# An attention loop bound by TensorE: shift and values moved into the projections' block, maxima two pairs ahead, and x split inside the loop

## The edit

- Maxima are made two pairs ahead of the scores (before: one), and q and k three pairs ahead (before: two), with four buffers for q and k instead of three.
- The transposes of the shift and the value tile move from the second half to the first, in front of the projections; their PSUM banks change.
- Four of the first eight value tiles come between the first maxima, the other four in the first four pairs.
- The x of batches 2 to 7 is split in the attention loop on GpSimd, into a ring of three, instead of in the expert stage.
- The transposes of y go to `m_ps`.

```diff
-                    if b >= 12 and b % 2 == 0 and (b - 12) // 2 < 3 * NPAIR:
+                    if b >= 12 and b % 2 == 0 and (b - 12) // 2 < 2 * NPAIR + 2:
                         casts(pool, (b - 12) // 2)
...
-        q_ps, k_ps, v_ps, shift_ps, wo_ps, yT_ps = st_ps[:, 2], g_ps[:], st_ps[:, 2], st_ps[:, 3], st_ps[:, 3], st_ps[:, 0]
+        q_ps, k_ps, v_ps, shift_ps, wo_ps, yT_ps = st_ps[:, 2], g_ps[:], st_ps[:, 1], st_ps[:, 0], st_ps[:, 3], m_ps[:, 0]
...
+        def pe_first_values(pe, i):
+            below(pe, v_ready, i - 1)
+            values(st_ps[:, i % 2], i).then_inc(v_mm, 1)
...
         def pe_half(pe, p, h):
-            if pair_ok(p + 1):
+            if pair_ok(p + 2):
...
-                pe_maxima(pe, p + 1, s)
+                pe_maxima(pe, p + 2, s)
+                if p == -2:
+                    pe_first_values(pe, s)
...
+            if h == 0 and pair_ok(p + 1):
...
+                below(pe, exp_done, i + 1)
+                pe.wait_ge(max_done, 4 * p + 8)
+                for qt in range(QT):
+                    last = nc.tensor.transpose(shift_ps[:, qt * P:qt * P + P], nmax[:, (p + 1) % 2, qt], t.ident[:])
+                last.then_inc(shift_mm, 1)
+            if h == 0 and pair_ok(p) and pair_ok(p + NPAIR):
+                if p % NPAIR == 0 and p > 0:
+                    pe.wait_ge(x_split, p // NPAIR * 2)
+                pe.wait_ge(exp_done, i + 1)
+                values(v_ps, p + NPAIR).then_inc(v_mm, 1)
...
-            if h == 0 and pair_ok(p + 2):
+            if h == 0 and pair_ok(p + 3):
...
-                project(k_ps, p + 2, 1).then_inc(k_mm, 1)
+                project(k_ps, p + 3, 1).then_inc(k_mm, 1)
...
-            if h == 1 and pair_ok(p + 1):
-                below(pe, exp_done, i + 2)
-                below(pe, y_added, (p - 2) // 2)
-                pe.wait_ge(max_done, 4 * p + 8)
-                for qt in range(QT):
-                    last = nc.tensor.transpose(shift_ps[:, qt * P:qt * P + P], nmax[:, (p + 1) % 2, qt], t.ident[:])
-                last.then_inc(shift_mm, 1)
-            if h == 1 and pair_ok(p) and pair_ok(p + NPAIR):
-                values(v_ps, p + NPAIR).then_inc(v_mm, 1)
+            if h == 0 and 0 <= p < 4:
+                pe.wait_ge(exp_done, i + 2)
+                values(wo_ps, p + 4).then_inc(v_mm, 1)
...
         def dve_half(dve, p, h):
-            if pair_ok(p + 1):
-                dve_maxima(dve, p + 1, 2 * h)
+            if pair_ok(p + 2):
+                dve_maxima(dve, p + 2, 2 * h)
             if h == 0 and p % 2 == 1 and pair_ok(p - 2):
                 dve_reciprocal(dve, (p - 3) // 2, 1)
...
+            b = p // NPAIR + 2
+            if h == 0 and 0 <= p and b < B and p % NPAIR in (1, 4):
+                xh, xl = x_parts(b)
+                if p % NPAIR == 1:
+                    below(pool, k_mm, NPAIR * (b - 2))
+                    nc.gpsimd.tensor_copy(xh, t.yacc[:, b * N:b * N + N]).then_inc(x_split, 1)
+                else:
+                    pool.wait_ge(x_split, 2 * b - 3)
+                    nc.gpsimd.tensor_tensor(xl, t.yacc[:, b * N:b * N + N], xh, ALU.subtract).then_inc(x_split, 1)
```

More of the change, by code:

```diff
@@ L639, in sem @@
             return ctx.enter_context(nc.semaphore(name))
-        q_hi, q_lo = sb("q_hi", [P, 3, N], F32R), sb("q_lo", [P, 3, N], F32R)
-        k_hi, k_lo = sb("k_hi", [P, 3, N], F32R), sb("k_lo", [P, 3, N], F32R)
+        q_hi, q_lo = sb("q_hi", [P, 4, N], F32R), sb("q_lo", [P, 4, N], F32R)
+        k_hi, k_lo = sb("k_hi", [P, 4, N], F32R), sb("k_lo", [P, 4, N], F32R)
         v_sb = sb("v_sb", [P, 3, QT, N])
@@ L658, in attention @@
         o_ps, g_ps = psum("o_ps", [P, N]), psum("g_ps", [P, N])
-        q_ps, k_ps, v_ps, shift_ps, wo_ps, yT_ps = st_ps[:, 2], g_ps[:], st_ps[:, 2], st_ps[:, 3], st_ps[:, 3], st_ps[:, 0]
-        consts_set, consts_ready = sem("consts_set"), sem("consts_ready")
+        q_ps, k_ps, v_ps, shift_ps, wo_ps, yT_ps = st_ps[:, 2], g_ps[:], st_ps[:, 1], st_ps[:, 0], st_ps[:, 3], m_ps[:, 0]
+        consts_set, consts_ready, x_split = sem("consts_set"), sem("consts_ready"), sem("x_split")
         q_mm, k_mm, v_mm, wo_mm = sem("q_mm"), sem("k_mm"), sem("v_mm"), sem("wo_mm")
@@ L694, in x_parts @@
         def x_parts(b):
-            return t.xs[:, b * 2 * N:b * 2 * N + N], t.xs[:, b * 2 * N + N:(b + 1) * 2 * N]
+            at = b % 3 * 2 * N
+            return t.xs[:, at:at + N], t.xs[:, at + N:at + 2 * N]
         def project(out, p, which):
@@ L704, in values @@
         def values(out, i):
-            b, half, c = i // 8, i // 4 % 2, i % 4
+            b, half, c = i // NPAIR, i // 4 % 2, i % 4
             xh, xl = (x[:, c * P:c * P + P] for x in x_parts(b))
@@ L713, in v_to, with v_count @@
             return v_sb[:, i // 4 % 3, i % 4]
+        def v_count(i):
+            return i + 1 if i < 4 or i > 11 else 2 * i - 2 if i < 8 else 2 * i - 11
         def pe_scores(pe, p, s):
-            b3, bank = p % 3, s % 2 * 2
+            b4, bank = p % 4, s % 2 * 2
             kc = slice(s * P, s * P + P)
@@ L719, in pe_scores @@
                 for head, rows in HEADS:
-                    nc.tensor.matmul(st_ps[:, bank + head], k[rows, b3, kc], q[rows, b3], start=n == 0, stop=False)
+                    nc.tensor.matmul(st_ps[:, bank + head], k[rows, b4, kc], q[rows, b4], start=n == 0, stop=False)
             if s == 0:
@@ L729, in pe_maxima @@
             for head, rows in HEADS:
-                last = nc.tensor.matmul(m_ps[:, head], q_hi[rows, p % 3, qt * P:qt * P + P], k_hi[rows, p % 3], start=True, stop=True)
+                last = nc.tensor.matmul(m_ps[:, head], q_hi[rows, p % 4, qt * P:qt * P + P], k_hi[rows, p % 4], start=True, stop=True)
             last.then_inc(m_done, 1)
@@ L737, in pe_values_in @@
                 below(pe, o_copied, p)
-                pe.wait_ge(v_ready, p // 4 * 4 + 4)
+                pe.wait_ge(v_ready, v_count(p // 4 * 4 + 3))
             for head, rows in HEADS:
@@ L743, in pe_values_in @@
             last.then_inc(pv_done, 1)
+        def pe_first_values(pe, i):
+            below(pe, v_ready, i - 1)
+            values(st_ps[:, i % 2], i).then_inc(v_mm, 1)
         def pe_half(pe, p, h):
             s, i = 2 * h, 4 * p + 2 * h
-            if pair_ok(p + 1):
+            if pair_ok(p + 2):
                 if h == 0:
-                    pe.wait_ge(q_high, p + 2)
-                    pe.wait_ge(k_high, p + 2)
-                pe_maxima(pe, p + 1, s)
+                    pe.wait_ge(q_high, p + 3)
+                    pe.wait_ge(k_high, p + 3)
+                else:
+                    below(pe, y_copied, (p - 3) // NPAIR)
+                pe_maxima(pe, p + 2, s)
+                if p == -2:
+                    pe_first_values(pe, s)
             if pair_ok(p):
@@ L756, in pe_half @@
                     pe.wait_ge(k_low, p + 1)
+                else:
+                    pe.wait_ge(shift_ready, min(p + 2, PAIRS))
+                    pe.wait_ge(v_ready, v_count(min(p + NPAIR, PAIRS - 1)))
                 below(pe, exp_done, i - 1)
-                if h == 1:
-                    below(pe, y_copied, (p - 3) // NPAIR)
                 pe_scores(pe, p, s)
                 below(pe, exp_done, i)
[L762 to L765, removed]
+                pe.wait_ge(q_low, min(p + 3 + h, PAIRS))
+                if h == 1:
+                    if p < 4:
+                        pe.wait_ge(v_ready, v_count(p + 4))
                     below(pe, y_added, (p - 2) // 2)
                 pe_scores(pe, p, s + 1)
-            if pair_ok(p + 1):
-                pe_maxima(pe, p + 1, s + 1)
+            if pair_ok(p + 2):
+                pe_maxima(pe, p + 2, s + 1)
+                if p == -2:
+                    pe_first_values(pe, s + 1)
             for done in (i - 2, i - 1):
@@ L775, in pe_half @@
                 pe.wait_ge(e_added, 3 * p)
-                pe.wait_ge(k_low, min(p + 3, PAIRS))
+                pe.wait_ge(k_low, min(p + 4, PAIRS))
                 for n in range(4):
@@ L787, in pe_half @@
                 last.then_inc(sums_done, 1)
+            if h == 0 and pair_ok(p + 1):
+                if p == -1:
+                    pe.wait_ge(consts_ready, 1)
+                    pe.wait_ge(consts_set, 6)
+                    pe.wait_ge(v_ready, 4)
+                below(pe, exp_done, i + 1)
[8 more added lines that the diff above has]
+                values(v_ps, p + NPAIR).then_inc(v_mm, 1)
             b = finishing(p, 3)
@@ L791, in pe_half @@
                 pe.wait_ge(y_added, 4 * b + 4)
-                pe.wait_ge(exp_done, min(i + 1, 4 * PAIRS))
+                pe.wait_ge(max_done, min(4 * p + 10, 4 * PAIRS))
                 for qt in range(QT):
@@ L795, in pe_half @@
                 last.then_inc(yT_done, 1)
-            if h == 0 and pair_ok(p + 2):
+            if h == 0 and pair_ok(p + 3):
                 below(pe, exp_done, i + 2)
-                below(pe, q_low, p + 2)
```

(54 more changed lines are left out.)

## The program it belongs to

```
xn  = layernorm(x)                       # x: 8 x 512 x 128, float32
Q, K, V = xn @ W.T + b                   # 16 heads of 64
w   = softmax(Q K^T * scale * adaptive_scale)
y   = xn + (w V) @ Wo.T + bo
attn = layernorm(y) * gamma + beta
ffn  = sum over the 2 chosen of 8 experts of (silu(xn W1^T + b1) W2^T + b2)
out = x + attn + ffn
```

## Where the time went without the edit

| | |
|---|---|
| median of 3 runs | 1114.61 us (1113.82 to 1114.85) |
| the profiled execution | 1113.91 us, span 1112.0 us |
| TensorE busy | 1034.1 us, 93% |
| VectorE busy | 673.1 us, 61% |
| ScalarE busy | 630.7 us, 57% |
| GpSimd busy | 791.4 us, 71% |
| TensorE busy between 400 and 1000 us | 600.00 of 600 us |
| granted clock in that stretch | 1.00 |

### Its profile

One profiled execution on the slowest core, in us unless ns is written; L12 is line 12 of the kernel. 1 busy time (PEld: TensorE's weight loads), 2 busy tenths in 40 slices (PEclk: granted clock), 3 DMA queues, 4 the chain that ended last, 5 costly groups with the idle time before them and its releaser, 6 DMA issues. The chain is left out here.

```text
span 1112.0 us, 18199 instructions
## 1 busy us (share of the span) xinstructions
PE 1034.1 (93%) x6387; PEld 635.4 (57%) x6387; DVE 673.1 (61%) x871; ACT 630.7 (57%) x1141; POOL 791.4 (71%) x535
## 2 busy tenths in 40 slices
PE   4636899896999999999999999999999999999997
PEld 4536899794555555555555555555555555555554
DVE  7493355343566666666656656666666666656665
ACT  3734666563655556555665565556556555655562
POOL 0364688850677777777788777877887787688875
PEclk9968999998999999999999999999999999999999
DMA  7701122121011111112111111111111112111111
GB/s 228 190 1 37 53 68 66 49 65 36 6 25 24 24 25 27 27 32 50 27 25 43 25 25 24 45 25 24 25 43 27 27 32 51 27 25 43 25 24 43
DMA packets 56596, 46.95 MB, mean 42 GB/s; under 512 B 10992, under 2 KB 45120, under 8 KB 56512
## 3 DMA queue, kind: packets, MB, share of 16 engines
q1 hardware_dynamic: 52160, 36.91, 12.9%
q0 software_dynamic: 4352, 8.92, 3.2%
HBM read 20.64 MB, written 8.91 MB: 27 GB/s over the span
## 5 line engine op out<-in xcount | busy, mean ns | idle before, releaser
L916 DVE TENSOR_REDUCE nmax<-m_ps 128x2 f32<-128x1024 f32 x256 | 311.2, 1216 | 98.1 <-PE m_ps L730 97.3
L854 ACT ACTIVATE e_sb<-st_ps 128x1024 f32<-128x1024 f32 x256 | 248.8, 1023 | 132.1 <-PE st_ps L724 129.0
L1012 POOL TENSOR_TENSOR e_sum<-e_sum,e_sb 128x1024 f32<-128x1024 f32 x126 | 299.9, 2380 | 25.9 <-ACT e_sb L854 16.1
L741 PE MATMUL o_ps<-e_sb,v_sb 128*64 128x512 f32 x1024 | 247.9, 605 | 0.0
L1012 POOL TENSOR_TENSOR e_sum<-e_sb 128x1024 f32<-128x1024 f32 x63 | 150.6, 2390 | 46.0 <-ACT e_sb L854 45.2
L1038 POOL TENSOR_TENSOR o_sb<-o_sb,r_rows 128x512 f32<-128x512 f32 x62 | 78.2, 1283 | 121.2 <-DMA r_rows<-r_inv 121.2
L922 DVE RECIPROCAL r_inv<-g_ps 128x256 f32<-128x256 f32 x62 | 108.5, 1751 | 51.5 <-PE g_ps L778 51.5
L741 PEld LDWEIGHTS o_ps<-e_sb,v_sb 128*64 128x64 f32 x1024 | 62.2, 136 | 113.9 <-issue 74.3
L927 DVE SCALAR_TENSOR_TENSOR q_lo<-st_ps,bias_all,q_hi 128x512 fp32r<-128x512 f32 x64 | 48.0, 751 | 128.9 <-ACT q_hi L885 128.9
L730 PE MATMUL m_ps<-k_hi,q_hi 64*128 64x512 f32 x512 | 115.9, 448 | 3.7 <-DVE nmax L916 2.7
L551 POOL DMA_INDIRECT exp_x_blk<-xn_rows,slot_token x72 | 81.6, 1134 | 37.3 <-PE exp_x_ps L486 22.5
(11 more groups left out here) (214 smaller groups left out, 1661.2 us busy)
## 6 DMA issues: line engine op xcount, KB each, us to landing
r_rows<-r_inv SPq DMA_DIRECT2D x248, 64.0 KB, 2.0
y_rows<-exp_y_blk SPq DMA_DIRECT2D x36, 128.0 KB
pre_w_in<-in_w_v SPq DMA_DIRECT2D x16, 256.0 KB, 5.0
pre_xn<-in_x SPq DMA_DIRECT2D x4, 512.0 KB, 5.9
xn_rows<-pre_xn SPq DMA_DIRECT2D x4, 512.0 KB, 7.2
x_in<-in_x SPq DMA_DIRECT2D x8, 256.0 KB, 3.1
out<-out_sb SPq DMA_DIRECT2D x7, 256.0 KB, 2.6
exp_x_blk<-xn_rows,slot_token POOLq DMA_INDIRECT x72, 2.9
```

The costliest lines, as they stand in the source:

```text
L741: last = nc.tensor.matmul(o_ps[rows], v_sb[:, p // 4 % 3, kc, c0:c0 + HD], e_sb[:, i % 4, head], start=kc == 0, stop=kc == 3)
L854: nc.scalar.activation(e_sb[:, i % 4], st_ps[:, s % 2 * 2:s % 2 * 2 + 2], ACT.Exp).then_inc(exp_done, 1)
L916: nc.vector.tensor_reduce(nmax[:, p % 2, qt, 0:P:HD], m_ps[:], axis=AX.X, op=ALU.max, negate=True).then_inc(max_done, 1)
L1012: nc.gpsimd.tensor_tensor(e_sum[:, p % 4], first, e_sb[:, i % 4], ALU.add).then_inc(e_added, 1)
```

## Timing with the edit

Slower: a run takes 1.1% more time than it did.

The change made the kernel slower: 1125.95 us median (1125.61 to 1126.18) against 1114.21 us (1113.33 to 1114.85), a ratio of 1.0106 with a 95% interval of 1.0088 to 1.0123, or 11.7 us. The profiled execution has a span of 1124.3 us, against 1112.0.

What follows compares the result with a forecast made beforehand. TensorE was taken to set the time in the attention loop. The terms -7.3, -10, -1 and +28 summed to about +9 us, taken as +7.5 us: 1122 us, range 1110 to 1131 us, slower at 0.72.

Steps and rivals of the forecast that it cites:

- A wait of 0.9 us, 31 times, +28 us: Attention loop: without the moved block TensorE waits 0.9 us for VectorE's first maximum behind a reciprocal, some 31 times, +28 us.
- a little off: End of that wait in the loop: it might hide a switch of tiling, so about +9 us was taken as +7.5 us.
- The casts out of the expert stage, -7.3 us: Expert stage: six casts of x leave GpSimd, twelve blocks at 0.61 us give -7.3 us; waits in the loop take them.
- Joining the shift and the value tile to the projections, 0.15 us a pair, -10 us: Attention loop: one change of tiling drops out, 1.28 us becomes 1.13 us, about -10 us over 64 pairs.
- The start, -1 us: Start of the attention, reordered: put at -1 us.
- The other way that it named: Attention loop: reciprocal overlaps more (wait 0.3 us) or joined block saves more, about 1104 us; faster by over 0.2%: 0.2.

## Afterwards

### Why the prediction was right, and where its sum was off

The change made the kernel 11.7 us slower, and the main cause is one wait: on VectorE a reciprocal of the row sums stands in order ahead of a reduction whose buffer TensorE needs, and the block that had covered it (the transposes of the shift and a value tile) was moved away. TensorE's next matmul then starts 0.85 us late and the one after it 0.10 us more, once in two pairs, 30 times: 28.5 us. With VectorE's order alone altered, so that the reduction comes first, the changed kernel took 1105.3 us instead of 1125.95; with the reciprocal made 0.40 us shorter, the wait fell by 0.39 us and the time to 1116.33 us.

- **A wait of 0.9 us, 31 times, +28 us: right in mechanism and size.** It was read off the kernel before: the reduction ended 0.4 us ahead of TensorE's need, and 1.28 us of cover was to go. The trace after has 0.95 us, 30 times. The prediction took a little off because the end of the wait might hide a switch; it hid nothing, and the first start after it came 0.10 us late.
- **The casts out of the expert stage, -7.3 us: right.** Done alone on the kernel before they gave 7.4 us, and in the loop GpSimd had the room: TensorE stayed busy 100.00 of 100 us there. In the profile of the changed kernel the attention begins 6.6 us earlier.
- **Joining the shift and the value tile to the projections, 0.15 us a pair, -10 us: right in kind, too small.** With VectorE's order altered, so that the wait is gone, two pairs take 25.55 us instead of 25.98, so it is about 0.22 us a pair, some 14 us over 64 pairs. The prediction looked at the block alone, 1.28 us to become 1.13; it became 1.18, and a further 0.10 us is saved behind it, where the first projection now takes 0.24 us instead of 0.34. The Trainium skill, "TensorEngine Tiling (Array Packing)", section "Key Properties", states that changing the tiling mode drains TensorE. The trace is in line with it: where the tile shape changes from 128*128 to 64*128, the two starts around the change come at 0.33 and 0.34 us instead of 0.23, so that one change costs about 0.2 us.
- **The start, -1 us: wrong, +4.5 us up to the first row sums.** This is the term of the sum that was most mis-sized, and the prediction gave no rows for it. Of the 4.5 us, 1.3 are only order: the block of the third pair now stands ahead of these row sums and not behind them. Of the rest, about 2.1 us are the value tiles of the first three pairs, which moved into the loop at 0.70 us each; the fourth falls behind the first row sums and makes the first distance of row sums 0.7 us longer than the others. Put into a loop that TensorE bounds, work is not saved. About another 1 us is a net of other things. From the attention's first matmul to its first score it took 22.20 us (248.66 to 270.86) instead of 20.41 (255.24 to 275.65), although four value tiles fewer stand there: four more maxima, which wait for VectorE's reductions, and the projections of one more pair stand there too. In that stretch the granted clock was also low for longer: 0.50, the lower of its two levels (1.2 GHz), from 262 to 274 us, after waits of 0.53 to 1.32 us for one maximum after the other, with starts at 0.43 us; before, it was 0.66 from 267 to 272 and 0.71 from 272 to 277 us.
- **The end, not in the sum.** Maxima and projections run out one pair earlier, since they were begun one pair earlier. The last four distances of row sums are together 1.3 us shorter than before, where four plain ones would be 2.0 us longer, so 3.3 us come back (the last one is 21.97 us instead of 23.58). TensorE then reaches the last sums before GpSimd has added them and waits 1.6 us, and behind the last row sums it is 1.2 us more.

By the marks in the profiles, -6.6 for the casts, +4.5 at the start, +28.5 for the wait, -13 for the joined block (30 times 0.43), +0.7 for the fourth value tile, -3.3 and +1.2 at the end are +12.0 us, beside the 12.3 us by which the two spans differ. The stretch ahead of the attention alone varies by more than that rest: in the four profiles with fewer casts the attention began between 246.59 and 249.57 us.

The prediction's own terms, -7.3, -10, -1 and +28, add up to +9.7 us, from which it went down to 7.5. That this came within about 4 us of the 11.7 measured is partly luck, since the start that was missed (5.5 us) is offset in part by the joined block (4 us) and by the end (-3.3 and +1.2 us). The other way that it named, a reciprocal that overlaps more and a time of 1104 us, did not come: the wait had its full size at all 30 places.

What is not shown: the prices at the start and at the end come from the traces alone, and no run undid those parts by themselves.

### What to carry to other kernels

Before a block is moved on the engine that bounds the kernel, look at what the other engines do while it runs: the block is also time in which they get ready. Take the slack of each buffer that the bounding engine wants next (here 0.4 us), subtract the cover that goes away (1.28 us), and what is missing returns as a wait, however free the other engine is on average (VectorE was busy 60%). The cure is often the order in the other engine's list: the operation with a waiting reader first, the one whose result is wanted later behind it, and then a look at what that makes late.

### What the runs showed that was not expected

- A wait costs more than its recorded gap. TensorE's gap was recorded as 0.68 us, while the matmul started 0.85 us late and the one after it a further 0.10 us: the trace counts the gap from the recorded end of the last matmul, and while TensorE flows a matmul starts 0.17 us before that end.
- GpSimd's copy of x (128x512 to float32r) took 1.07 to 1.09 us each time between 190 and 220 us, in the expert stage of the kernel before, and 613 ns in the loop of the changed kernel. The profile does not say why.
- VectorE's reduction took 1.23 us as a rule and 1.16 us at some places behind a reciprocal (at 628.86 us in the changed kernel), but not at all of them: at 624.04 us in the kernel before it took 1.23.
- In the profile of the changed kernel with VectorE's order altered the granted clock was 0.50 from 250 to 260 us, against 1.00 in that window before and after the change, and its start up to the first row sums took 60.05 us instead of 58.07: the clock during the sparse start differs from run to run. That execution took 1109.74 us, the other three 1104.4 to 1105.48.
